# Rounding the feed-forward's weights to FP4 during the cross-attention, through a scratch tensor in device memory

## The diff under test

The nine `quantise_weights` calls of the second part are gone. Instead the 4,480 columns of weights ([128, 4480] in all, with w_gate, w_up and w_down side by side) are rounded in 28 pieces of 160 columns during rounds 1 to 30 of the cross-attention (the last two rounds repeat piece 27). In a round SyncE loads a piece in two transfers, VectorE scales it before chunk 3's `group_tops` of window 0 (five instructions) and rounds it before that of window 1 (five more), and SyncE stores it in a scratch tensor `w_rounded` in device memory at the start of the next round. The second part loads the whole tensor with one transfer, in place of three, and TensorE's turn of a weight piece waits for that transfer alone.

```diff
+PIECE = 10 * BLK
+WEIGHT_COLUMNS = 2 * IT * DM + TT * I
+PIECES = WEIGHT_COLUMNS // PIECE
+ROUNDS = PAIRS - 2
...
+    w_ffn = ((w_gate, 0), (w_up, IT * DM), (w_down, 2 * IT * DM))
+    w_rounded = nc.dram_tensor("w_rounded", (P, WEIGHT_COLUMNS), F32, kind="Internal").ap()
...
+    piece_in, piece = sb("piece_in", [P, PIECE]), sb("piece", [P, PIECE])
+    piece_step, piece_scale, piece_inv = sb("piece_step", [P, PIECE]), sb("piece_scale", [P, 10]), sb("piece_inv", [P, 10])
...
+        def load_piece(k):
+            first = min(k, PIECES - 1) * PIECE
+            end = first + PIECE
+            cut = next((at for _, at in w_ffn if first < at < end), first + PIECE // 2)
+            for at, stop in ((first, cut), (cut, end)):
+                w, begin = next((w, start) for w, start in w_ffn[::-1] if start <= at)
+                sp.dma_start(piece_in[:, at - first:stop - first], w[:, at - begin:stop - begin]).then_inc(piece_there, 16)
+
+        sp.sem_inc(piece_out, 16)
+        load_piece(0)
         for g in range(PAIRS + 1):
+            if 2 <= g <= ROUNDS + 1:
+                sp.wait_ge(piece_made, g - 1)
+                first = min(g - 2, PIECES - 1) * PIECE
+                sp.dma_start(w_rounded[:, first:first + PIECE], piece[:]).then_inc(piece_out, 16)
+                if g - 1 < ROUNDS:
+                    load_piece(g - 1)
...
+        sp.wait_ge(piece_out, 16 * (ROUNDS + 1))
...
+        def scale_piece(g):
+            dve.wait_ge(piece_there, 32 * g)
+            dve.tensor_reduce(piece_scale[:], blocked(piece_in[:]), AX.X, ALU.max, apply_absolute_value=True)\
+                .then_inc(piece_link, 1)
+            dve.wait_ge(piece_link, 1)
+            dve.tensor_scalar(piece_scale[:], piece_scale[:], 1.0 / 6.0, 1e-12, ALU.mult, ALU.max).then_inc(piece_link, 1)
+            dve.wait_ge(piece_link, 2)
+            dve.reciprocal(piece_inv[:], piece_scale[:]).then_inc(piece_link, 1)
+            dve.wait_ge(piece_link, 3)
+            dve.tensor_scalar(piece_inv[:], piece_inv[:], 1.0 - 2.0 ** -24, None, ALU.mult).then_inc(piece_link, 1)
+            dve.wait_ge(piece_link, 4)
+            dve.wait_ge(piece_out, 16 * g)
+            dve.tensor_tensor(blocked(piece[:]), blocked(piece_in[:]), over_blocks(piece_inv[:]), ALU.mult)\
+                .then_inc(piece_link, 1)
+
+        def round_piece():
+            dve.wait_ge(piece_link, 5)
+            dve.tensor_scalar(piece_step[:].bitcast(U32), piece[:].bitcast(U32), 0x7F800000, None, ALU.bitwise_and)\
+                .then_inc(piece_link, 1)
+            dve.wait_ge(piece_link, 6)
+            dve.tensor_scalar(piece_step[:], piece_step[:], 1.0, ROUND_HALF, ALU.max, ALU.mult).then_inc(piece_link, 1)
+            dve.wait_ge(piece_link, 7)
+            dve.tensor_tensor(piece[:], piece[:], piece_step[:], ALU.add).then_inc(piece_link, 1)
+            dve.wait_ge(piece_link, 8)
+            dve.tensor_tensor(piece[:], piece[:], piece_step[:], ALU.subtract).then_inc(piece_link, 1)
+            dve.wait_ge(piece_link, 9)
+            dve.sem_clear(piece_link)
+            dve.tensor_tensor(blocked(piece[:]), blocked(piece[:]), over_blocks(piece_scale[:]), ALU.mult)\
+                .then_inc(piece_made, 1)
...
+                if c == 3 and piece_there_now(g):
+                    if h == 0:
+                        scale_piece(g)
+                    else:
+                        round_piece()
                 if there(g, ("S", h, c)):
                     group_tops(g, h, c)
...
-        for dst, src in ((gate_in, w_gate), (up_in, w_up), (down_in, w_down)):
-            sp.dma_start(dst[:], src).then_inc(ffn_in, 16)
+        sp.dma_start(weights[:], w_rounded).then_inc(ffn_in, 16)
...
-        def quantise_weights(k):
-            dve.wait_ge(ffn_in, 16 * 3)
-            piece = blocked(weight_piece(k))
-            scaled(link, hidden_room, piece)
-            rounded(link, hidden_room, piece)
-            dve.sem_inc(weight_quantised, 1)
...
-            if t < WEIGHT_PIECES:
-                quantise_weights(t)
             if ahead("Q", t) is not None:
                 take_q(ahead("Q", t))
...
             elif what == "weight":
-                pe.wait_ge(weight_quantised, k + 1)
+                pe.wait_ge(ffn_in, 16)
                 ins = turn_weight(k)
```

More of the change, by code:

```diff
@@ L121, in there, with build, cross_attention @@
     return not isinstance(g, int) or use_there(g, use)
-def build(nc, x, ctx_t, mask, w_pack, w_out, out, **later):
+BLK = 16
+I = 704
+IT = -(-I // P)
+PIECE = 10 * BLK
+WEIGHT_COLUMNS = 2 * IT * DM + TT * I
+PIECES = WEIGHT_COLUMNS // PIECE
+ROUNDS = PAIRS - 2
+assert PIECES * PIECE == WEIGHT_COLUMNS and PIECES <= ROUNDS
+ROUND_HALF = 1.5 * 2.0 ** 22
+def build(nc, x, ctx_t, mask, w_pack, w_out, w_gate, w_up, w_down, out, **later):
+    w_ffn = ((w_gate, 0), (w_up, IT * DM), (w_down, 2 * IT * DM))
+    w_rounded = nc.dram_tensor("w_rounded", (P, WEIGHT_COLUMNS), F32, kind="Internal").ap()
     with nc.sbuf_tensor("x_sb", [P, B * TT, DM], F32) as x_sb, nc.sbuf_tensor("ident", [P, P], F32) as ident:
         with ExitStack() as ctx:
-            cross_attention(nc, ctx, x, ctx_t, mask, w_pack, w_out, x_sb, ident)
+            cross_attention(nc, ctx, x, ctx_t, mask, w_pack, w_out, w_ffn, w_rounded, x_sb, ident)
         with ExitStack() as ctx:
-            self_attention_and_ffn(nc, ctx, x_sb, ident, out, **later)
-def cross_attention(nc, ctx, x, ctx_t, mask, w_pack, w_out, x_sb, ident):
+            self_attention_and_ffn(nc, ctx, x_sb, ident, out, w_rounded, **later)
+def cross_attention(nc, ctx, x, ctx_t, mask, w_pack, w_out, w_ffn, w_rounded, x_sb, ident):
     def sb(name, shape, dt=F32):
@@ L212, in cross_attention @@
     pv_done, o_taken = sem("pv_done"), sem("o_taken")
+    piece_there, piece_made, piece_out, piece_link = sem("piece_there"), sem("piece_made"), sem("piece_out"), sem("piece_link")
     y_summed, x_added = sem("y_summed"), sem("x_added")
@@ L439, in settle, with piece_there_now, blocked, over_blocks @@
                             dve.drain()
+        def piece_there_now(g):
+            return not isinstance(g, int) or 1 <= g <= ROUNDS
+        def blocked(t):
+            return t.rearrange("p (k e) -> p k e", e=BLK)
+        def over_blocks(t):
+            return t.unsqueeze(2).broadcast_to((P, PIECE // BLK, BLK))
+        def scale_piece(g):
[26 more added lines that the diff above has]
+                .then_inc(piece_made, 1)
         def one_window(g, h):
@@ L749, in _ @@
             all_pairs(False)
-I = 704
-IT = -(-I // P)
 FH, FD = 16, 16
@@ L758 @@
 UNITS = TT * (FH // HG)
-BLK = 16
 PHASE = 0.1 * math.sin(2.0 * math.pi * 0.25)
 OUT_EPS = 0.1 * math.sin(2.0 * math.pi * 0.5)
-ROUND_HALF = 1.5 * 2.0 ** 22
 ROUND_ONE = 1.5 * 2.0 ** 23
@@ L827, with self_attention_and_ffn @@
             USE[_use] = sum((use[0] in WIDE) == (_use[0] in WIDE) for use in USE)
-def self_attention_and_ffn(nc, ctx, x_sb, ident, out, sa_wq, sa_wk, sa_wv, sa_wo, sa_cols, sa_rows, rby, freqs, positions,
-                           w_gate, w_up, w_down):
+def self_attention_and_ffn(nc, ctx, x_sb, ident, out, w_rounded, sa_wq, sa_wk, sa_wv, sa_wo, sa_cols, sa_rows, rby, freqs, positions):
     def sb(name, shape, dt=F32):
@@ L859, in self_attention_and_ffn @@
     encoding = sb("encoding", [P, TT, DM])
-    gate_in = sb("gate_in", [P, IT * DM])
-    up_in = sb("up_in", [P, IT * DM])
-    down_in = sb("down_in", [P, TT * I])
+    weights = sb("weights", [P, WEIGHT_COLUMNS])
+    gate_in, up_in, down_in = (weights[:, at:at + n] for at, n in
+                               ((0, IT * DM), (IT * DM, IT * DM), (2 * IT * DM, TT * I)))
     gateT = sb("gateT", [P, 2, IT * P])
@@ L914, in self_attention_and_ffn @@
     narrow_full, narrow_free = sem("narrow_full"), sem("narrow_free")
-    weight_quantised = sem("weight_quantised")
     xq_ready, xq_biased, x_beta_ready = sem("xq_ready"), sem("xq_biased"), sem("x_beta_ready")
@@ L933, in weight_piece @@
         at = k % 3 * 2 * P
-        return down_in[:].rearrange("p (r i) -> p r i", i=I)[:, :, at:min(at + 2 * P, I)]
+        return down_in.rearrange("p (r i) -> p r i", i=I)[:, :, at:min(at + 2 * P, I)]
     @block.sync
```

## What the kernel has to compute

```python
def fp4_quant_dequant(x):            # blocks of 16 along the last dimension
    xb = x.reshape(shape[:-1] + (shape[-1] // BLOCK, BLOCK))
    scale = jnp.maximum(jnp.max(jnp.abs(xb), axis=-1, keepdims=True) / 6.0, 1e-12)
    xn = xb / scale
    idx = jnp.searchsorted(_MID, jnp.abs(xn))
    return (_GRID[idx] * jnp.sign(xn) * scale).reshape(shape)

def fp4_linear(x, w):
    return jnp.einsum('bsk,nk->bsn', fp4_quant_dequant(x), fp4_quant_dequant(w))

def ffn(x, w_gate, w_up, w_down):    # w_gate, w_up [704, 256], w_down [256, 704]
    h = silu(fp4_linear(x, w_gate)) * fp4_linear(x, w_up)
    return fp4_linear(h, w_down)

x = x + cross_attention(layernorm(x), ctx, mask)    # top 32 of 4096 scores
x = x + self_attention(layernorm(x))
x = x + ffn(layernorm(x))
```

## The kernel as it stood

| | |
|---|---|
| time, median of 3 runs | 2650.14 us (2649.21 to 2651.4) |
| the profiled execution, own time | 2650.19 us |
| its span in the trace | 2648.4 us |
| PE busy | 2536.4 us (96%) |
| PEld (weight loads) busy | 1813.6 us (68%) |
| DVE busy | 2067.3 us (78%) |
| ACT busy | 2109.1 us (80%) |
| POOL busy | 128.4 us (5%) |
| DMA traffic | 42.49 MB, mean 16 GB/s |

### One profiled run, no edit

One profiled execution on the slowest core, in us unless ns is written; L12 is line 12 of the kernel. 1 busy time (PEld: TensorE's weight loads), 2 busy tenths in 40 slices (PEclk: granted clock), 3 DMA queues, 4 the chain that ended last, 5 costly groups with the idle time before them and its releaser, 6 DMA issues. The chain is left out here.

```text
span 2648.4 us, 69628 instructions
## 1 busy us (share of the span) xinstructions
PE 2536.4 (96%) x26068; PEld 1813.6 (68%) x26068; DVE 2067.3 (78%) x7770; ACT 2109.1 (80%) x3198; POOL 128.4 (5%) x276
## 2 busy tenths in 40 slices
PE   6999999999999999999999999999999999948887
PEld 3777777777777777777777777777777776735564
DVE  4877777888778787777778887777877777859777
ACT  4888888888888888888888888888888887826772
POOL 0000000000000000000000000000000000010000
PEclk9999999999999999999999999999999999967998
DMA  2000000020000000010000000100000000010000
GB/s 92 8 10 9 9 9 9 5 70 8 8 9 9 8 9 9 25 56 9 9 9 5 7 9 7 53 27 8 9 9 9 9 9 5 4 68 1 2 7 10
DMA packets 43889, 42.49 MB, mean 16 GB/s; under 512 B 24032, under 2 KB 38528, under 8 KB 43648
## 3 DMA queue, kind: packets, MB, share of 16 engines
q1 hardware_dynamic: 43648, 40.18, 4.9%
HBM read 39.12 MB, written 1.05 MB: 15 GB/s over the span
## 5 line engine op out<-in xcount | busy, mean ns | idle before, releaser
L360 DVE MAX8 cand<-scores 128x8 f32<-128x128 f32 x4096 | 825.5, 277 | 242.9 <-issue 242.8
L404 DVE SCALAR_TENSOR_TENSOR probs<-scores,top,probs 128x1024 f32<-128x1024 f32 x512 | 646.8, 1292 | 154.6 <-POOLq L307 154.6
L500 ACT ACTIVATE probs<-scores,neg_max 128x1024 f32<-128x1024 f32 x512 | 590.1, 1164 | 1.8 <-DVE neg_max L380 1.8
L476 ACT ACTIVATE scores<-ring 128x1024 f32<-128x1024 f32 x512 | 503.9, 1025 | 15.6 <-PE ring L635 7.4
L635 PE MATMUL ring<-keys,q_x 64*128 64x512 f32 x2048 | 510.0, 617 | 5.7 <-issue 5.7
L658 PE MATMUL o_acc<-pt,values 128*64 128x128 f32 x8192 | 506.5, 277 | 0.0
L476 ACT ACTIVATE pt<-ring 128x1024 f32<-128x1024 f32 x512 | 498.8, 1038 | 6.2 <-PE ring L650 6.2
L604 PE MATMUL ring<-wv_x,ctx_sb 128*128 128x128 f32 x4096 | 492.8, 279 | 0.1
L604 PEld LDWEIGHTS ring<-wv_x,ctx_sb 128*128 128x128 f32 x4096 | 468.5, 192 | 27.4 <-issue 26.4
L596 PE MATMUL ring<-ctx_sb,wk_x 128*128 128x512 f32 x1024 | 467.8, 600 | 0.0
L658 PEld LDWEIGHTS o_acc<-pt,values 128*64 128x64 f32 x8192 | 444.8, 137 | 17.3
(11 more groups left out here) (184 smaller groups left out, 1522.9 us busy)
## 6 DMA issues: line engine op xcount, KB each, us to landing
ctx_sb<-ctx_t SPq DMA_DIRECT2D x16, 1024.0 KB, 5.2
wq_x<-w_pack SPq DMA_DIRECT2D x32, 128.0 KB, 2.4
wk_x<-w_pack SPq DMA_DIRECT2D x32, 128.0 KB, 2.3
wv_x<-w_pack SPq DMA_DIRECT2D x32, 128.0 KB, 2.1
wo_x<-w_out SPq DMA_DIRECT2D x32, 128.0 KB, 2.0
x_sb<-x SPq DMA_DIRECT2D x1, 1024.0 KB, 5.6
out<-x_out SPq DMA_DIRECT2D x8, 128.0 KB, 1.7
gate_in<-w_gate SPq DMA_DIRECT2D x1, 768.0 KB, 6.6
```

The lines of the kernel that those rows point to most:

```text
L360: last = dve.max(cand[:, h, head, 8 * k:8 * k + 8], scores[:, h, head, k * GRP:(k + 1) * GRP])
L404: dve.scalar_tensor_tensor(out=probs[:, head, chunk], in0=scores[:, par, head, chunk], scalar=top[:, par, head, TOPK - 1:TOPK], in1=probs[ ...
L476: return act.activation(dst, src, ACT.Copy)
L500: act.activation(probs[:, head, chunk], scores[:, par, head, chunk], ACT.Exp, bias=neg_max[:, par, head:head + 1], scale=float(D) ** -0.5, ...
```

## On the chip

The edit hardly moved the run time (-0.31%).

| | before | after |
|---|---|---|
| time, median of 7 runs each | 2650.23 us (2649.21 to 2655.74) | 2641.94 us (2640.42 to 2645.18) |
| ratio, 95% interval | | 0.9969 (0.9957 to 0.998) |
| the profiled execution, own time | 2650.19 us | 2643.46 us |
| its span | 2648.4 us | 2641.6 us |
| DVE busy | 2067.3 us (78%) | 2122.5 us (80%) |

What follows compares the result with a forecast made beforehand. TensorE was taken to bound the cross-attention and VectorE the start of the second part. 2650.1 us less 14 us from the slots, with 0 for the added work, gave 2636 us, 8 times in 10 between 2626 and 2646.

Steps and rivals of the forecast that it cites:

- VectorE bounds the weight slots: Start of the second part: VectorE is the bound, busy 35.66 and 33.41 of 38 us, TensorE 30 and 31.
- the added work in the cross-attention costs next to nothing: Cross-attention: 2 to 2.8 us of VectorE a round, half in each window, counted as 0, at worst a few us.
- the slots win 14 us: Second part: nine slots without rounding win 1.8 us each at most, 16 us together, taken as 14 us.
- the floor of a slot: Behind the weights: exponentials, logits, turned probabilities and their eviction alone repeat every 4.82 us, TensorE at full clock.
- a floor near 15 us of gain: Second part's slots: with its clock low, TensorE's own 61 of 76 us limit the gain to near 15 us.
- the strongest way to the other side: Cross-attention: masks 1.4 us late in each of 30 rounds, TensorE waits, 42 us more, 2678 us; slower: 0.07.
- the piece transfers are small and early: Transfers: pieces are small and early, and the single transfer of rounded weights is there before slot 1; no cost counted.

## Review

### Why the time fell by 8 us, and where the prediction was right and wrong

The main cause: VectorE's rounding of the weights bounded most of the first nine slots of the second part (slots 0 to 6 in the chain of waits), and it left them. With that rounding simply left out, and nothing put anywhere else, the kernel took 0.9968 (0.9956 to 0.9979) of the time before; the change took 0.9969 (0.9957 to 0.998). In the trace slots 0 to 9 fell from 70.97 to 60.28 us, VectorE's work in them from 64.4 to 21.2 us.

**That VectorE bounds the weight slots: right.** It was busy for 35.66 of 38 us there, and a plain slot lasted 6.6 us. In the chain of waits of the kernel before nearly all of slots 0 to 6 is VectorE's; slot 7 is the first from which it leaves VectorE. In three traces with the rounding in the slots, slots 0 to 9 took 70.97, 70.56 and 70.51 us. Without it they took 60.28 to 66.54 us in five traces.

**That the added work in the cross-attention costs next to nothing: right within a few us, but one reason for it was wrong and its size too small.** The prediction put 2 to 2.8 us of VectorE a round, about 1.4 us of them in a window in which VectorE does not wait. Measured are 3.9 us, 1.4 in the first window and 2.5 in the second, and in the second VectorE did wait, for 2.02 us before chunk 6's scores. Over 30 rounds its waits for scores and for the flag shrank by 99.9 us, 3.3 us a round, while TensorE stayed busy: for 1995.84 us of the 2,000 between 300 and 2300 us, against 1996.01 before. The margin is larger than used: with about 2.6 us more rounding in each round the ratio was 0.997 (0.996 to 0.998), with TensorE still gapless. With the added work alone, the rounding kept in the slots too, the kernel was 0.3 to 5.3 us slower; its trace shows no place for that, and whether it is real stays open.

The pieces cost more than their share of columns. One part of it is two of the ten instructions, which together took 0.8 us a round more than their like, each time while GpSimd worked (see the last section). The other is that an instruction has a part that doesn't shrink with its columns. A multiply of 512 columns took 0.69 us in the slots and one of 160 columns 0.326 us here: 31% of the columns, 47% of the time. The Trainium skill, "VectorE: DVE Perf Modes", section "The TRN2 errata — SBUF-src ops pay a fixed extra latency per instruction", gives (N + 151) / 0.96 ns for an fp32 `tensor_tensor` add. Worked out for 160 columns that is an estimate of 324 ns; the trace agrees, with 326 ns in the median for the add and for the multiply.

**That the slots win 14 us: the step that was mis-sized.** The prediction took 1.8 us a slot as the most, nine times, and 14 us as the sum, which gave 2636 us with a range of 2626 to 2646. The kernel won 8.3 us, 5.7 us less than that term; its 2641.94 us lie in the range because the range is wide, and not because the sum was right. The prediction took the floor of a slot, 4.82 us, from slots behind the weights, where TensorE ran at full clock. The slots won 10.7 us in the profiled execution and the kernel 8.3 us in the medians. What stands in the way is TensorE's own part, and that depends on its granted clock. Slots 0 to 9 without the rounding, in order of the clock granted in them:

| kernel | slots 0 to 9 | PE busy | granted clock |
|---|---|---|---|
| changed kernel | 60.28 us | 49.29 us | 0.83 |
| changed kernel, rounding's middle three times | 60.36 us | 49.31 us | 0.83 |
| kernel before, rounding left out | 62.71 us | 51.41 us | 0.79 |
| changed kernel, 190 extra turns ahead | 66.54 us | 55.92 us | 0.72 |
| changed kernel, 110 extra turns ahead | 66.44 us | 55.91 us | 0.71 |

With the rounding in the slots the same stretch had a clock of 0.71 in all three traces and lasted 70.5 to 71.0 us. So at 0.71 the change wins about 4 us in the slots and at 0.83 about 10.7. Why the clock comes out as 0.71 in one execution and 0.83 in another is open. The prediction had seen the low clock and named a floor near 15 us of gain from TensorE's 61 busy us, but it took this floor for a bound that hardly bites. It also counted nine equal slots. In fact slots differ: slots 3 and 5 won 2.1 and 2.7 us, more than the 1.8 that were to be the most, and slot 1 won 0.3 us at a clock of 0.50; slot 2 (8.74 us) and slot 6 (6.77 us) are filled by TensorE, which there also makes the next batch's queries or keys, slot 6 even at a clock of 1.00. Slot 6 grew from 6.62 us, and slot 9 from 5.48 to 6.14 us.

**What was given back behind the slots was not foreseen.** In the profiled executions 4.1 us were lost between slot 10 and the end, with the same matmuls at a clock of 0.88 in place of 0.90. The other traces show the same stretch, from slot 10 to the end of the span:

| kernel | slot 10 to the end | granted clock |
|---|---|---|
| kernel before | 207.5 us | 0.90 |
| kernel before, with the added work of the cross-attention | 207.4 us | 0.90 |
| kernel before, 110 extra turns ahead | 207.5 us | 0.90 |
| changed kernel, rounding's middle three times | 207.9 us | 0.91 |
| kernel before, rounding left out | 208.4 us | 0.91 |
| changed kernel, 110 extra turns ahead | 210.8 us | 0.89 |
| changed kernel, 190 extra turns ahead | 211.0 us | 0.89 |
| changed kernel | 211.7 us | 0.88 |

The three kernels that round in the slots agree within 0.2 us; the five others gave back 0.4 to 4.2 us. So it is not a fixed cost of the change, but it came only where the rounding had left the slots, and most of it where the clock was lower. How much of it is in the medians can't be read from single traces. It was not tried to hold the clock fixed, so the dependence on it is shown by comparing traces, not by setting it.

**What the prediction named as the strongest way to the other side, that TensorE waits for masks which come 1.4 us late in each of 30 rounds, and 2678 us: did not happen.** TensorE's idle time ahead of its turns of the probabilities was 8.8 us in all rounds together, before and after. With the longer rounding TensorE was still busy for 1995.62 us of the same 2,000.

**That the piece transfers are small and early and the rounded weights are there before slot 1: right.** The rounded weights (2240 KB, issued at 2333.6 us) landed 10.1 us after their issue and so 26 us ahead of slot 0, a piece 2.4 us after its own, and no TensorE wait in slots 0 to 9 names them.

### What to carry to other kernels

Work that bounds a short stage can be moved to a long one in which its engine has waits, even at more than twice its cost: here about 48 us of VectorE (nine pieces of 5.39 us) left the slots, about 118 us (3.9 us in 30 rounds) came in the cross-attention, and TensorE, the bound of that stage, still had no gap. Before counting the gain, take the next bound from the very slots that are to shrink, with their granted clock, and not from quieter ones behind them. List all waits of the engine in the receiving stage, and ask besides when the consumer needs the result: that margin can be larger than any single wait (here 1.4 and 5.07 us of piece work a round stayed hidden, and the single waits before the change were 2.02 to 4.9 us).

### What the runs showed of the hardware

The granted clock was down soon after dense work. With 190 extra 128x128 turns of the identity ahead of the second part's first rows, TensorE was busy with them for 22.6 us without a gap and granted 1.00 in the last of it, up to 2.10 us before the first rows. Then came a short turn, a wait of 0.69 us and the projection, during which the clock was at half (1.2 GHz):

```profile
2344.00:2348.00 4.00, 4.00 (x39) 4.00 (x38) 3.66 (x11) 0.00 (x0) 0.00 (x0) 1.00 0.02 4
2348.00:2352.00 4.00, 3.14 (x29) 2.91 (x27) 3.16 (x19) 0.76 (x2) 0.00 (x0) 1.00 0.00 0
2352.00:2356.00 4.00, 2.07 (x7) 1.52 (x8) 1.06 (x3) 0.60 (x1) 1.26 (x1) 0.66 0.01 2
2356.00:2360.00 4.00, 4.00 (x11) 3.19 (x10) 0.00 (x0) 0.00 (x0) 0.00 (x0) 0.50 0.00 0
```

The turns did raise and hold the clock: nothing but turns ran on TensorE between 2332 and 2348 us, and the granted clock was 0.90 and then 1.00, where without them it was 0.50. The Trainium skill, "TensorE: Matmul & The Clock Gate", section "Part 4: PE-mode transpose", says that transposes do not count as busy time in the same way and that the full clock does not engage for them. The trace differs, for `pe.transpose` of float32 at 128x128, and the measurement decides. The profile calls these turns MATMUL, so it does not show in which mode they ran.

The time of a run went with its mean granted clock. The ten runs of the kernel with 190 turns lay between 2636.66 us at a mean clock of 0.986 and 2653.49 us at 0.978, while the seven runs of the changed kernel spread over 4.8 us.

Two of the five rounding instructions on VectorE took more than twice as long as their like: the second 0.65 us and the fourth 0.735 us in the median of 30, where, in the kernel that repeats them, the second and third pass took 0.24 and 0.33 us. Both began while GpSimd was at work on an addition of its own in SBUF, and ended just behind it. GpSimd in the same round:

```profile
1057.58 0.75 POOL L350 TENSOR_TENSOR y_both<-y_heads 128x256 f32<-128x256 f32 x1 [0.21 <-POOL flag_int L344]
1058.58 0.81 POOL L352 TENSOR_TENSOR x_sb<-x_sb,y_both 128x256 f32 x1 [0.24 <-POOL y_both L350]
```

VectorE's second instruction (1057.79 to 1058.44) ended 0.11 us behind the first of these, its fourth (1058.83 to 1059.56) 0.17 us behind the other. It is the same in all rounds: of the changed kernel's 300 piece instructions 60 began while such an addition of GpSimd ran. They took 0.65 us or more and ended 0.1 to 0.2 us behind it; none of the other 240 took over 0.33 us. No run moved GpSimd's additions away, so that they hold VectorE's instruction up is read from this coincidence and not tested.
